# Message-passing layer on one core: layer norm in place in two halves, x loaded twice, bias as a two-byte product, row pairs interleaved with the degree counting

## The diff under test

- Layer norm is written over x in `acc` instead of into `h`; TensorE turns it from there. x for the final sum is loaded a second time, two tiles ahead, into `x_row`.
- Squares, root and scale factors are made for the first 56 tiles; the pairs then begin, and the squares of the other 42 tiles are put between them, two per pair for 21 pairs.
- 28 counts run alone instead of 42; the other 70 are put between the pairs, five per three pairs, so 42 pairs have counts and 7 have none.
- The bias is cut into three bf16 parts, in rows 0, 32 and 64 of `bias`, and added with one bf16 product per tile.
- A table tile is now `acc` times the degree factor, one operation per tile; ScalarE makes lots 3, 6, 9, 11 and 13 between the last pairs, VectorE the other nine.
- The relation rows are loaded after pair 10; their gate and table are made by ScalarE at the end of the block. GpSimd clears 84 tiles, and VectorE the last 14 tiles of `acc` at the start of `stage_4`.

```diff
         PART = 14
         PARTS = [0, 1, 2, 3, 6, 4, 5]
         FREE = 5
-        ALONE = 42
-        BY_DVE = 9
-        MIXED = (z.NT - ALONE) // 2
+        ALONE = 28
+        EARLY = 4
+        SECOND = 68
+        MIXED = -(-(z.NT - ALONE) * 3 // 5)
+        ACT_LOTS = [3, 6, 9, 11, 13]
+        DVE_LOTS = [lot for lot in range(LOTS) if lot not in ACT_LOTS]
         acc = t["acc"]
 
...
         w_agg = sb("w_agg", [P, 2, D], F32)
-        rel = sb("rel", [P, z.KT, D], F32)
+        rel_all = sb("rel_all", [P, z.KT * (D + z.DM)], F32)
+        rel = rel_all[:, 0:z.KT * D].rearrange("p (k d) -> p k d", d=D)
         gate_w = sb("gate_w", [P, D], F32)
         gate_b = sb("gate_b", [P, 1], F32)
         logit = sb("logit", [P, z.KT], F32)
         gate = sb("gate", [P, z.KT], F32)
-        gated = sb("gated", [P, z.KT, z.DM], F32)
+        gated = rel_all[:, z.KT * D:z.KT * (D + z.DM)].rearrange("p (k d) -> p k d", d=z.DM)
         prod = gated
 
         total = sb("total", [P, z.NT], F32)
...
-        h = work[:, 0, :].rearrange("p (s k d) -> p s k d", s=2, k=2)
+        x_row = work[:, 0, :].rearrange("p (s k d) -> p s k d", s=2, k=2)
         h_t = work[:, 1, :].rearrange("p (s d) -> p s d", s=2)
         base_row = work[:, 2, :].rearrange("p (s k d) -> p s k d", s=2, k=2)
-        junk = [work[:, 0, k * D:k * D + D] for k in range(4)]
-        halves = flat(work[:, 1:3, :])[:, 0:PART * (D // 2)].rearrange("p (t d) -> p t d", t=PART)
+        halves = rel_all[:, 0:PART * (D // 2)].rearrange("p (t d) -> p t d", t=PART)
 
         pt = [ctx.enter_context(nc.psum_tensor(f"turn{n}", [P, 512], F32)) for n in range(4)]
...
+        junk = [ps_w[:, k * D:k * D + D] for k in range(2)]
 
         flat_set = sem("src_flat_set")
         src_in = sem("src_in")
...
+                def store_pair(pair):
+                    s = pair % 2
                     sp.wait_ge(x_added, pair + 1)
-                    hold(sp, passed[0])
-                    sp.dma_start(dram["base_out"][ds(pair * (2 * P), 2 * P), :].rearrange("(t p) d -> p t d", p=P),
+                    sp.dma_start(dram["base_out"][pair * (2 * P):(pair + 1) * (2 * P), :].rearrange("(t p) d -> p t d", p=P),
                                  base_row[:, s, :, :]).then_inc(row_out[s], 16)
 
-                def store_lot(lot):
-                    sp.wait_ge(dve_rows, lot + 1)
...
-                    for s in range(2):
-                        store_pair(j * 2 + s, s)
-                sp.wait_ge(norm_col, 1)
-                for pair in range(MIXED, PAIRS):
-                    store_pair(pair, pair % 2)
-                    if pair % 2 == 1 and (pair - MIXED) // 2 < BY_DVE:
-                        store_lot((pair - MIXED) // 2)
+                load_row(0)
+                load_row(1)
+                lots = 0
+                for pair in range(PAIRS):
+                    if pair >= MIXED:
+                        sp.wait_ge(norm_col, 1)
+                        while lots < 2 + pair - MIXED:
+                            store_lot(lots)
+                            lots += 1
+                    store_pair(pair)
+                    if pair + 2 < PAIRS:
+                        load_row(pair + 2)
+                for n in range(lots, len(DVE_LOTS)):
+                    store_lot(n)
                 sp.wait_ge(row_out[0], 16 * (PAIRS // 2 + 1))
                 sp.wait_ge(row_out[1], 16 * (PAIRS // 2))
...
+                act.wait_ge(bias_cut, 4)
+                nc.scalar.copy(bias[0:1, :], b_part[0:1, 0, :]).then_inc(bias_ready, 1)
+                nc.scalar.copy(bias[32:33, :], b_part[32:33, 1, :]).then_inc(bias_ready, 1)
...
-                for n, c in enumerate(PARTS):
-                    c *= PART
+                def mean(n):
+                    c = PARTS[n] * PART
                     act.wait_ge(total_ready, n + 1)
                     nc.scalar.mul(minus_mean[:, c:c + PART], total[:, c:c + PART], -1.0 / D).then_inc(mean_ready, 1)
                     act.wait_ge(mean_ready, n + 1)
-                    for k in range(PART):
-                        at_least(act, square_ready, n * PART + k + 1 - len(junk))
-                        nc.scalar.activation(junk[(n * PART + k) % len(junk)], acc[:, c + k, 0:D], ACT.Square, bias=minus_mean[:, c + k:c + k + 1],
-                                             accum_out=square[:, c + k:c + k + 1]).then_inc(square_ready, 1)
-                act.wait_ge(square_ready, z.NT)
-                nc.scalar.activation(std[:, :], square[:, :], ACT.Sqrt, bias=t["eps"][:, :], scale=1.0 / D).then_inc(std_ready, 1)
+
+                def squares(m):
+                    n, k = divmod(m, PART)
+                    if k == 0:
+                        mean(n)
+                    c = PARTS[n] * PART + k
+                    at_least(act, square_ready, m + 1 - len(junk))
+                    nc.scalar.activation(junk[m % len(junk)], acc[:, c, 0:D], ACT.Square, bias=minus_mean[:, c:c + 1],
+                                         accum_out=square[:, c:c + 1]).then_inc(square_ready, 1)
+
+                def root(c0, c1, m):
+                    act.wait_ge(square_ready, m)
+                    nc.scalar.activation(std[:, c0:c1], square[:, c0:c1], ACT.Sqrt, bias=t["eps"][:, :],
+                                         scale=1.0 / D).then_inc(std_ready, 1)
+
+                def layernorm(pair):
+                    act.wait_ge(ln_ready, 2 if pair * 2 < EARLY * PART else 4)
+                    for tile in (pair * 2, pair * 2 + 1):
+                        last = nc.scalar.activation(acc[:, tile, 0:D], acc[:, tile, 0:D], ACT.Relu,
+                                                    bias=shift[:, tile:tile + 1], scale=rstd[:, tile:tile + 1])
+                    last.then_inc(h_ready, 1)
+
+                def turned_back(pair):
+                    act.wait_ge(h_turned, pair + 1)
+                    at_least(act, summed, pair - 1)
+                    nc.scalar.copy(h_t[:, pair % 2, :], ps_turn[pair % 2][:, :]).then_inc(t_ready, 1)
+
+                def row(pair):
+                    s = pair % 2
+                    act.wait_ge(summed, pair + 1)
+                    at_least(act, row_out[s], 16 * (pair // 2))
+                    nc.scalar.copy(flat(base_row[:, s, :, :]), ps_out[s][:, :]).then_inc(row_ready, 1)
+
+                def scale(n):
+                    lot = ACT_LOTS[n]
+                    act.wait_ge(norm_ready, 1)
+                    act.wait_ge(h_turned, lot_done(lot))
+                    for k in range(lot * LOT, lot * LOT + LOT):
+                        last = nc.scalar.activation(acc[:, k, 0:D], acc[:, k, 0:D], ACT.Copy, scale=src_norm[:, k:k + 1])
+                    last.then_inc(act_rows, 1)
+                    act.wait_ge(act_rows, n + 1)
+                    act.wait_ge(norm_col, 1)
+                    act.dma_start(dram["h_tab"][lot * LOT * P:(lot + 1) * LOT * P, :].rearrange("(t p) d -> p t d", p=P),
+                                  acc[:, lot * LOT:(lot + 1) * LOT, 0:z.DX]).then_inc(hs_out[batch_of[lot]], 16)
+
+                for m in range(EARLY * PART):
+                    squares(m)
+                root(0, EARLY * PART, EARLY * PART)
+                layernorm(0)
+                layernorm(1)
+                turned_back(0)
+                left, lots = EARLY * PART, 0
+                for pair in range(PAIRS):
+                    if pair == MIXED:
+                        act.wait_ge(deg_ready, 1)
+                        nc.scalar.activation(src_norm[:, :], src_norm[:, :], ACT.Sqrt).then_inc(root_ready, 1)
+                    if pair + 1 < PAIRS:
+                        turned_back(pair + 1)
+                    if pair + 2 < PAIRS:
+                        layernorm(pair + 2)
+                    row(pair)
+                    if pair == 10:
+                        load_rel()
+                    if left < z.NT:
+                        squares(left)
+                        squares(left + 1)
+                        left += 2
+                        if left == z.NT:
+                            root(EARLY * PART, z.NT, z.NT)
+                    if pair > MIXED and lots < len(ACT_LOTS) and PAIRS - pair <= 2 * (len(ACT_LOTS) - lots) and (
+                            lot_done(ACT_LOTS[lots]) <= pair + 2):
+                        scale(lots)
+                        lots += 1
+                for n in range(lots, len(ACT_LOTS)):
+                    scale(n)
+
                 act.wait_ge(prod_ready, 1)
                 for k in range(z.KT):
-                    nc.scalar.activation(junk[k], prod[:, k, 0:D], ACT.Copy, accum_out=logit[:, k:k + 1]).then_inc(logit_ready, 1)
+                    at_least(act, logit_ready, k - 1)
+                    nc.scalar.activation(junk[k % 2], prod[:, k, 0:D], ACT.Copy, accum_out=logit[:, k:k + 1]).then_inc(logit_ready, 1)
                 act.wait_ge(logit_ready, z.KT)
```

(205 more changed lines are left out.)

100 lines of the change are left out of this document (33 added, 67 removed).

## The program it belongs to

```python
def reference(x, src, dst, edge_type_500, relation_emb, msg_w, msg_b, upd_w, upd_b, gate_w, gate_b):
    h = maximum(layernorm(x), 0.0)                      # eps 1e-5
    h_hc, r_hc = to_hypercomplex(h, 4), to_hypercomplex(relation_emb, 4)
    r_uv = r_hc[edge_type]
    m = clifford_linear(h_hc[src] * r_uv, msg_w, msg_b)
    gate = sigmoid(r_uv.reshape(E, -1) @ gate_w.T + gate_b)
    m = m * gate[:, :, None]
    norm = maximum(deg_src[src] * deg_dst[dst], 1.0) ** (-0.5)
    m = m * norm[:, None, None]
    h_agg = segment_sum(m, dst, num_segments=12500)
    return x + clifford_linear(h_hc + h_agg, upd_w, upd_b).reshape(12500, -1)
```

## The kernel as it stood

| | |
|---|---|
| measured time, median of 3 | 2445.73 us (2445.21 to 2446.49) |
| profiled execution, its own time / its span | 2443.78 us / 2442.1 us |
| busy in the span: TensorE, VectorE, ScalarE, GpSimd | 95%, 90%, 76%, 68% |
| first instruction of `stage_4` in the trace | 338.59 us |
| granted TensorE clock, 40 to 120 us / 120 to 280 us | 0.64 / 1.00 |
| square of one tile on ScalarE, start to start | 0.49 us |
| building one count's one-hots on VectorE (1.21 + 0.96 us, overlapping), start to start | 2.01 us |
| pair without counts, start to start (260.29 to 263.46 us on GpSimd) | 3.17 us |
| bf16 product of `count`, 98 columns, mean | 208 ns, 32 of them within 1.66 us |
| sum over 14 tiles on GpSimd (4.02 + 5.27 + 0.21 us) | 9.8 us |
| `acc` clears on GpSimd, 35, 28, 21 and 14 tiles | 7.6, 6.1, 4.6, 3.1 us |

### One profiled run, no edit

How to read it: one execution, slowest core, us unless ns; L and a number is a source line. 1 busy time by engine, 2 the same in 40 slices (tenths; PEclk the granted TensorE clock), 3 DMA queues, 4 the chain that set the end, 5 groups by cost and what they waited for, 6 DMA issues and landing times. The chain is left out here.

```text
span 2442.1 us, 57453 instructions
## 1 busy us (share of the span) xinstructions
PE 2316.0 (95%) x18531; PEld 2196.9 (90%) x18531; DVE 2202.0 (90%) x3895; ACT 1858.3 (76%) x2529; POOL 1653.7 (68%) x1721
## 2 busy tenths in 40 slices
PE   5799939999999999999999999999999999999998
PEld 4588639999999999999999999999999999999977
DVE  8987939999999999999999999999999999999877
ACT  5844668888888888778888888888887788888755
POOL 6522477777777777777777777777777777777512
PEclk8699969999999999999999999999999999999999
DMA  9011655454454545545454444555545554555366
GB/s 302 13 56 56 204 161 132 131 131 131 131 131 131 132 130 132 132 131 131 131 131 131 131 131 131 131 131 131 130 132 131 131 129 131 130 130 129 93 216 210
DMA packets 244016, 328.06 MB, mean 134 GB/s; under 512 B 33513, under 2 KB 190453, under 8 KB 243985
## 3 DMA queue, kind: packets, MB, share of 16 engines
q0 software_dynamic: 78624, 218.57, 34.2%
q1 hardware_dynamic: 156765, 101.58, 14.2%
q10 hardware_dynamic: 8596, 7.52, 1.0%
HBM read 287.00 MB, written 40.55 MB: 134 GB/s over the span
## 5 line engine op out<-in xcount | busy, mean ns | idle before, releaser
L824 POOL DMA_INDIRECT hrow<-h_tab,idx x1563 | 1478.1, 946 | 483.5 <-issue 464.2
L926 PE MATMUL ps_rel<-table,one 128*128 128x258 f32 x12504 | 1612.3, 285 | 68.0 <-ACT one L877 38.8
L926 PEld LDWEIGHTS ps_rel<-table,one 128*128 128x128 f32 x12504 | 1542.1, 190 | 114.2 <-issue 114.2
L862 ACT CAST high<-ps_rel 128x771 fp32r<-128x771 f32 x521 | 414.5, 796 | 386.4 <-DVE ps_rel L1004 386.4
L869 ACT ACTIVATE one<-typ_b,rel_id 128x768 fp32r<-128x768 f16 x783 | 676.3, 930 | 2.9 <-DMA typ_b<-typ_row 2.9
L1008 DVE TENSOR_TENSOR low<-ps_rel,high 128x771 fp32r<-128x771 f32 x521 | 500.9, 961 | 118.9 <-ACT high L862 115.2
L877 ACT ACTIVATE one<-one 128x2304 fp32r<-128x2304 f32 x261 | 556.5, 2132 | 0.0
L1004 DVE TENSOR_TENSOR ps_rel<-ps_rel,hrow 128x771 f32<-128x771 f32 x521 | 502.2, 964 | 16.5 <-PE ps_rel L926 6.3
L996 DVE TENSOR_SCALAR member<-iota,place 128x130 fp32r<-128x130 f16 x1566 | 422.0, 339 | 0.0
L942 PE MATMUL ps_sum<-high,member 128*128 128x258 f32 x1563 | 396.2, 282 | 1.7 <-DVE low L1008 1.7
L942 PE MATMUL ps_sum<-low,member 128*128 128x258 f32 x1563 | 395.8, 281 | 0.0
(11 more groups left out here) (125 smaller groups left out, 1040.7 us busy)
## 6 DMA issues: line engine op xcount, KB each, us to landing
typ_b<-typ_row SPq DMA_DIRECT2D x261, 192.0 KB
hrow<-h_tab,idx POOLq DMA_INDIRECT x1563
base_out<-work SPq DMA_DIRECT2D x49, 256.0 KB, 2.2
acc<-in_x SPq DMA_DIRECT2D x6, 1792.0 KB, 14.8
h_tab<-acc SPq DMA_DIRECT2D x9, 899.5 KB, 5.5
row<-base_out SPq DMA_DIRECT2D x14, 512.0 KB, 4.1
out<-done_row POOLq DMA_DIRECT2D x14, 512.0 KB, 4.8
row<-base_out SPq DMA_DIRECT2D x14, 384.0 KB, 3.5
```

Source lines behind the costliest of these rows:

```text
L824: nc.gpsimd.indirect_dma_start(rows, None, dram[table], bass.IndirectOffsetOnAxis(ap=index, axis=0)).then_inc(landed, 16)
L862: nc.scalar.copy(high[:, places(q), 0:z.DX], ps_rel[q % 2][:, :, 0:z.DX]).then_inc(high_ready[q], 1)
L926: mm = nc.tensor.matmul(ps_rel[q % 2][:, c, 0:z.DM], one[:, g, k, col:col + P], t["table"][:, k, a, :], start=(k == 0 and a == 0), stop=(k ...
```

## Forecast, written ahead of the run

TensorE was taken to bound the pairs while it counts; 90 + 193 + 18 + 3 + 10 = 314 us to the next block, 24 us earlier, with 2103 us behind unchanged and 2 us allowed for a clear: 2424 us, 2414 to 2438.

## Timing with the edit

The edit saved 0.86% of the run time.

The kernel after takes 2424.5 us (median of 4 runs, 2422.85 to 2425.19) against 2445.47 us before (4 runs); the ratio is 0.9914, 95% interval [0.9897, 0.9931]. The profiled execution took 2425.19 us, its span is 2422.5 us.

A forecast was written before the change was run, and what follows sets the result against it.

The forecast's parts named there:

- Pace of the pairs: TensorE over 49 pairs and 70 counts: 2.8 us per pair, 0.8 per count, 193 us against 200 before.
- First turn: Start of the block, ScalarE squaring 56 tiles instead of 98: first turn on TensorE near 90 us instead of 109.69.
- Early pairs: GpSimd's two late row sums of 9.8 us between the first pairs: may hold them up by 3 us.
- The last pairs: Five ScalarE lots of 4.0 us between the final pairs: from 2.8 to about 6.3 us each, adding some 18 us.
- The end: From the final pair to the next block: about 10 us remain of 28, for relation gate, table, VectorE's chain, two clears.
- the clear in the next block: Clear moved past the changed block: runs mostly beside that block's first loads, 2 us allowed.
- The way to a slower kernel: ScalarE's longer round: 5.3 us instead of 4.1 over 42 counting pairs, costing 50 us, giving 2474; slower had chance 0.04.

## Afterwards

### Why the prediction came out right, and what in it did not

The block that was changed works on pairs (256 rows: four turns, bias and weight products on TensorE, copies on ScalarE, an addition of x on GpSimd, a store) and on counts (groups of 16 bf16 products for the out-degrees). The time was forecast at 2424 us and is 2424.5 us. The total was right, but partly by chance: the pairs' own pace was forecast 23 us too slow, the waits around them and the end 31 us too short, and the largest share of the gain was given to the wrong part of the change.

**The main cause of the gain is the bias product.** With the new bf16 product alone in the old kernel the time was 2415.86 us, 29 us less than before. With the whole change except that product it was 2459.71 us, 15 us more than before. The forecast had credited the earlier start with 19 to 20 us and the faster pairs with 7.

**Pace of the pairs: mis-sized.** The forecast took 0.2 us off each bias product, hence 2.8 us per pair and 0.8 us per count, 193 us for all. In the trace after, a pair with two counts takes 3.88 us (4.69 before), of which 1.5 are the counts, so TensorE's own work is near 49 x 2.4 + 70 x 0.75 = 170 us. The bias steps gave 0.4 us per pair as forecast. The other 0.4 us came from the neighbours, which the forecast left as they were. In the traces with the old fp32r product (2 rows, four-byte type) the weight products of the two tiles take 1.06 and 0.97 us and two counts 1.59 us; with the bf16 product they take 0.87, 0.87 and 1.50 us. With the bf16 products put back in the places of the fp32r ones it was the same (3.89 us, 2423.09 us), so the place has no part in it. The trace before shows a gap of 0.33 us on the weight-load side ahead of one of the two bias products of a pair, charged to no wait; with bf16 these gaps are gone. The Trainium skill, "TensorE: Matmul & The Clock Gate", section "Back-to-back issue gap", gives 262 cycles for 256 columns, an estimate of 0.109 us at 2.4 GHz; the trace's bf16 step of 0.10 to 0.11 us, at a granted clock of 1.00, agrees. Whether the type or the number of rows (2 before, 128 now) makes the neighbours faster was not tried apart.

**First turn: right in mechanism, 3 us better.** The first product that turns rows was forecast near 90 us, since ScalarE squares only 56 tiles first, and came at 86.97 us: the squares began at 54.87 us and not near 57, and took 28.4 us as forecast. But the earlier start is worth less than its 23 us: with all 98 tiles squared first (and 40 counts alone instead of 28) the first turn fell back by 21.6 us and the time rose by 7.0 us only. More counts run alone in that time, and they close at 236.4 us instead of 253.7 us; the pairs left behind them, 14 instead of 7, give back all of that and the 7.0 us.

**Early pairs: mis-sized.** GpSimd's two row sums between the early pairs were to cost 3 us; the stretch lost about 13. From the first turn to the close of the counts it is 166.7 us, while 42 pairs at 2.4 and 70 counts at 0.75 us are 153 us. TensorE stood for 8.2 us of the difference, 3.7 us until 116.1 us and 3.9 us until 132.7 us, each time behind a ScalarE that waited over 5 us for a store of rows whose addition had queued on GpSimd behind one of these row sums. The rest goes with a lower granted clock (0.80 from 80 to 120 us, 0.96 from 120 to 160 us). With all squares and row sums ahead of the pairs, so 35 counting pairs and 58 counts between them, the same stretch took 127.8 us against 127.5 us of TensorE's own work.

**The last pairs: too short, and wrong in reason.** The forecast put five lots of 4.0 us on ScalarE between them, and so 20 + 18 = 38 us for seven pairs; it gave the transfers no cost there. The lots took only 2.90 us each, and yet it was 47.8 us from the close of the counts to the last copy: ScalarE waited 16.6 us in four waits for stores of `base_out`, with the DMA engines full (share 1.00 from 257 to 302 us). With half of the table's bytes stored at that time these waits were 7.7 us and the kernel took 2415.10 us, 9.4 us less; with x not loaded again they were 13.7 us and the time 2419.34 us. The Trainium skill, "DMA: Bandwidth & Descriptors", section "Issuing engines are not separate DMA queues", says that transfers started by different engines share the same 16 DMA engines; the trace agrees, as a 256 KB store started by SyncE at 263.00 us let ScalarE go on only at 270.70 us, beside 0.9 MB table stores that SyncE and ScalarE had both started, while the median such store lands in 2.1 us. Part of one of the four waits has another source: while VectorE scaled 63 tiles without a break (257.78 to 275.42 us), one addition on GpSimd lasted 14.07 us instead of 1.3, and its store, started at 276.57 us, ended ScalarE's wait of 4.95 us at 281.10 us. What this hold costs in time was not tried; the DMA engines were nearly full through it (share 0.86 or more).

**The end: too short.** 10 us were forecast behind the last pair, and it was 18.0 us. GpSimd's last addition and a wait of 4.0 us for table stores take 7.0 us from the last copy, then come two clears of 10.7 us together; the clears of as many tiles had 6.1 + 4.6 us before, so they alone filled the forecast. The relation gate and table, 6.2 us on ScalarE, run beside this. In turn, the 2 us allowed for the clear in the next block did not appear (2103.0 us behind the block, 2103.5 before).

**The way to a slower kernel** (5.3 us per counting pair because ScalarE's round grows) did not occur: the 42 counting pairs took 166.7 us, 4.0 us each, and TensorE was busy without a gap from 200 to 260 us. But a slower kernel was nearer than the forecast thought: without the bias product the same order of work lost 15 us.

### What to carry to other kernels

Where TensorE sets the pace, look at small products between large ones in the trace and take their price from start to start, neighbours included: here a 2-row fp32r product had a step of 0.31 us and made its neighbours some 0.2 us longer, and a bf16 one of the same width had 0.11 us. Replacing two of them took 0.8 us off each pair, twice what the steps alone say. Before work is moved from an idle stretch to a crowded one, read the DMA share there: here the early start and the overlap brought more transfers into the stretch behind the counts, which had to carry the whole table, and the whole change ended 8.6 us behind its best part alone. Look also for one instruction that is many times longer than its like: here an addition on GpSimd ended only just behind a long run of VectorE's, and a store waited for it. A change made of several parts is worth running in its parts.

### What the runs showed of the hardware that was not expected

- The form of one product changes the time of the products around it: the weight products of a pair's two tiles (fp32, 256 columns, four instructions each) take 1.06 and 0.97 us beside fp32r products of 2 rows, and 0.87 us each beside bf16 products of 128 rows, at a granted clock of 1.00 in both.
- One addition of two 128x512 tiles on GpSimd lasted 14.07 us instead of 1.3 while VectorE ran 63 scalings of 128x256 tiles in a row. In all six kernels with such a run (the new one and five variants of it) one addition lasted 4.5 to 15.8 us and ended 1.13 us after the run. An addition that started 1.1 us into the run took only 1.40 us.
- With 0.9 MB stores from two engines in flight and a DMA share near 1, ScalarE waited 2.4 to 5.0 us for 256 KB stores that land in 2.1 us at the median.
- The scaling of a 128x256 tile on VectorE took 0.28 us from start to start with one multiplication by a column (63 tiles in 17.64 us), against 0.46 us with multiplication and addition before (seven in 3.2 us).
